# Linear experts spread over three engines, and a gate's reciprocal taken in four parts, in a transformer kernel on one core

## The chip, the cores and the metric

The kernel runs on one NeuronCore of one Trainium2 chip. The metric is the device time of one execution in microseconds (us). A core has TensorE (PE in the rows, its weight loads PEld), VectorE (DVE), ScalarE (ACT), GpSimd (POOL) and SyncE (SP), which here only issues transfers. Each engine runs its own instructions in order, and they meet at semaphores: an instruction can raise one by a count when it ends, and an engine can wait until one has reached a value.

## The reference

The input x is 8 sequences of 512 tokens with 128 channels in float32. Eight layers are added to it one after the other, each on the normalised x: attention with rotated queries, linear experts, an attention with a decay, the same linear experts again, the grouped attention, gated experts, a bilinear attention, and gated experts again. Two of them matter here.

The linear experts (`_L0_ffn_ref`): a router gives each token 8 logits, the best two get a softmax, and the output is the sum over the experts e of `gates[:, e] * ((x @ w_in[e].T) @ w_out[e].T)`. Nothing non-linear stands between the two products.

The grouped attention (`_L1_attn_a_ref`): 8 heads of width 32 over 2 key heads, a plain softmax, and then `out * silu(gate)` before the last projection, with `silu(g) = g / (1 + exp(-g))`. The gate has 256 channels for each token.

## The kernel before

The whole of x stays in SBUF as `core.x` (128 tokens on the partitions, 32 blocks of 128 channels); `core.xT` holds its normalised, transposed form for the next layer. The layers are eight stages, one after the other, each with semaphores of its own. Each works through 8 batches of 512 tokens (TB = 4 blocks of 128). Every stage ends a batch with the same four helpers: `norm_stats` on VectorE (lines 112 to 122), `norm_rstd` on GpSimd (line 127), `norm_apply` on VectorE (line 133, four instructions that write `xn`) and `norm_turn` on TensorE (line 141, four transposes), whose result ScalarE copies to `core.xT`.

**Linear experts** (`stage_ffn` with `hidden` None, from line 1025). At its start TensorE multiplies the two weight matrices of each expert into one, `both` (line 1166), and VectorE works out the router's gates. Then for each batch and each expert `down` (lines 1113 to 1124) makes 4 products of 128x128 into one of two PSUM banks, and `combine` on VectorE (lines 1216 to 1227) adds bank times gate to `core.x`: 4 scalar_tensor_tensor of 128x128 for each of 64 pairs of batch and expert, all on VectorE. TensorE may write a bank once `combine` of two experts before is done. A 128x128 float32 product shows as two matmul instructions, so an expert is 8. After the eighth expert VectorE runs `norm_stats`, waits for GpSimd's `norm_rstd`, runs `norm_apply`, and goes on to the next batch (lines 1236 to 1243); TensorE transposes `xn` behind the second expert of the next batch (`turn`). GpSimd has only `norm_rstd` here, ScalarE only the copy to `core.xT` (line 1184). Six of the eight batches run in a hardware loop (`Fori`, two batches a turn), the first and the last are written out.

**Grouped attention** (`stage_attention` with GROUPED, from line 358). A batch has 4 groups g of 2 heads, a group has 4 steps o, one for each 128 keys. In each step TensorE makes the scores of this step (line 673), the scores of a later unit from which only the row maxima are wanted (line 633, into `max_bank`, of which there is one place), and the product of probabilities and values of an earlier step (line 688). VectorE takes the maxima (`reduce`, line 935), and TensorE may start the scores of the next step only when the reduce is done, since the mask and unit behind them need the bank (`unit_masks` waits for `max_free`). What else happens in a step is laid down by `plan`: at o = 1 VectorE splits the maxima (lines 940 and 942) and takes the finished outputs (lines 956 and 959), at o = 2 it adds the maxima to the queries (line 949, twice). The preparation of the next batch is spread over the steps; its two "gate" items are in step (g, o) = (2, 0) and (2, 1). There TensorE makes the gate's products, ScalarE writes exp(-g) and g to SBUF (lines 776 and 777), and VectorE does this, at the end of step (2, 1), for the whole batch, 128x1024:

```python
nc.vector.tensor_scalar(gate_sig[:, :, :], gate_sig[:, :, :], 1.0, None, ALU.add).then_inc(gate_sum_ready, 1)
dve.wait_ge(gate_sum_ready, b + 1)
nc.vector.reciprocal(gate_sig[:, :, :], gate_sig[:, :, :]).then_inc(gate_recip_ready, 1)
```

GpSimd then multiplies gate and reciprocal (line 861). That product is wanted at the end of the next batch (line 866). The batches 1 to 6 again run in a loop; the gate of batch 0 is prepared ahead of it, and batches 0 to 6 each prepare the next one's.

Of the kernel before, what the change touches and what calls it, by code (L numbers as in the profile page):

```python
# [17 lines left out]
ALU = mybir.AluOpType  # L18
# [3 lines left out]
P = 128  # L22
B, T, C = 8, 512, 128
TB = T // P
# [335 lines left out]
def stage_attention(core, cfg, w, token_rows=None):  # L360
# [14 lines left out]
    BEFORE = len(PREP) + MAX_TILES  # L375
    assert MIDDLE % SPARES == 0 and G * NS % SLOTS == 0 and SLOTS % NP == 0 and NS % SP_ == 0 and NS % MP == 0
# [60 lines left out]
    with ExitStack() as ctx:  # L437
# [391 lines left out]
        def _(pool):  # L829
# [24 lines left out]
            def bank_item(body, n, b, item, place, tile):  # L854
# [34 lines left out]
        def _(dve):  # L889
            def bank_item(body, n, b, item, place, tile):  # L890
# [12 lines left out]
                if what == "gate" and at == 1:  # L903
# [3 lines left out]
                    dve.wait_ge(gate_sum_ready, b + 1)  # L907
                    nc.vector.reciprocal(gate_sig[:, :, :], gate_sig[:, :, :]).then_inc(gate_recip_ready, 1)
# [11 lines left out]
                return 0  # L920

# [103 lines left out]
def stage_ffn(core, w, experts, hidden):  # L1025
# [3 lines left out]
    E = experts  # L1029
    gated = hidden is not None  # L1030
    CHUNKS = -(-hidden // P) if gated else 0
    H = [min(P, hidden - c * P) for c in range(CHUNKS)] if gated else []
    names = ("weights_loaded", "xcur_even", "xcur_odd", "order_ready", "logits_full", "diff_ready", "exp_ready",
             "up_full", "silu_done", "hidden_done", "down_full", "combined", "var_ready", "rstd_ready", "xn_ready",
             "turned", "taken", "mixed_full", "mixed_taken", "router_loaded")
    (weights_loaded, xcur_even, xcur_odd, order_ready, logits_full, diff_ready, exp_ready, up_full, silu_done,
     hidden_done, down_full, combined, var_ready, rstd_ready, xn_ready, turned, taken, mixed_full,
     mixed_taken, router_loaded) = (core.sem(n) for n in names)
    xcur_ready = [xcur_even, xcur_odd]
    route_chain, chain = Count(core.sem("route_chain")), Count(core.sem("ffn_chain"))  # L1040

    with ExitStack() as ctx:
# [3 lines left out]
        N = B * TB  # L1046
# [7 lines left out]
        loads = []  # L1054
        if gated:
            wg, wu, wd = sb("wg", [P, E, hidden]), sb("wu", [P, E, hidden]), sb("wd", [P, E, CHUNKS, C])
            silu, hid = sb("silu", [P, 2, T]), sb("hidden", [P, 2, CHUNKS, T])
            gate_bank, up_bank = core.psum(ctx, "gate_bank", [P, 2, T]), core.psum(ctx, "up_bank", [P, 2, T])
            loads += [(wg[:, :, :], w["wg"].rearrange("e c i -> c e i")), (wu[:, :, :], w["wu"].rearrange("e c i -> c e i"))]
            loads += [(wd[0:H[c], :, c, :], w["wd"][:, c * P:c * P + H[c], :].rearrange("e i c -> i e c")) for c in range(CHUNKS)]  # L1060
        else:
            F = w["w_in"].shape[1] // P
            w_in, w_out, both = sb("w_in", [P, E, F, C]), sb("w_out", [P, E, F, C]), sb("w_both", [P, E, C])
            mixed_bank = core.psum(ctx, "mixed_bank", [P, 2, T])
            loads += [(w_in[:, :, :, :], w["w_in"].rearrange("e (f p) c -> p e f c", p=P)),
                      (w_out[:, :, :, :], w["w_out"].rearrange("e (f p) c -> p e f c", p=P))]
        down_bank = core.psum(ctx, "down_bank", [P, 2, T])
# [3 lines left out]
        def bodies(eng, emit):  # L1071
# [1444 lines left out]
```

## Time and profile before

| | us |
|---|---|
| three runs | 4307.96, 4309.92, 4314.76 |
| median | 4309.92 |
| profiled execution, its own time | 4329.7 |
| its span | 4327.5 |

The profiled execution is one more run, with the profiler on. Its span is the time from the first to the last recorded instruction. The profile lists busy time by engine, windows of time with the clock that TensorE was granted (1.00 is 2.4 GHz, 0.50 is 1.2 GHz), a timeline in which equal instructions in a row are merged into one line with their count (x4), and for each idle time in front of an instruction what ended it, as [2.61 <-DVE xn L133].

### The profile page before, as it was taken

How to read it: one execution, taken by the hardware profiler on the slowest of the kernel's cores; microseconds unless marked ns; L12 is line 12 of the kernel's file. 1: busy time of each engine (PE TensorE's matmuls, PEld its weight loads, DVE VectorE, ACT ScalarE, POOL GpSimd, SP SyncE). 2: the span in 40 equal slices, each digit the busy share in tenths (PEclk: the TensorE clock that was granted, in tenths of full speed). 3: DMA queues.
4: the chain of work that ended last, by engine and by line, in shares of the span. 5: the costliest groups of instructions: out<-in, count | busy, mean ns of one | idle time of the engine just before them, and what ended most of it. 6: DMA issues, size and time to landing. Idle time of an engine off the chain costs nothing. (4 is left out here: it accounts for less than half of the span.)

```text
span 4327.5 us, 71615 instructions
## 1 busy us (share of the span) xinstructions
PE 3556.4 (82%) x22503; PEld 2181.1 (50%) x22546; DVE 3005.1 (69%) x5699; ACT 2410.3 (56%) x4606; POOL 1809.5 (42%) x1726
## 2 busy tenths in 40 slices
PE   3888876799999999999998758898869758888596
PEld 1444455466666666666666643333337513232374
DVE  3666646799898999898999565666543457778533
ACT  1433420699999999999998102333324435556343
POOL 2221100677667767667665023333207611010075
PEclk9988978899999999999999778999979869999698
DMA  2222210111111111111110111212111222121113
GB/s 59 48 45 40 39 47 14 40 25 25 27 23 25 25 25 25 23 25 25 25 22 18 52 50 38 57 40 57 30 51 52 76 55 50 33 55 25 51 52 96
DMA packets 142917, 171.59 MB, mean 40 GB/s; under 512 B 21016, under 2 KB 104156, under 8 KB 142560
## 3 DMA queue, kind: packets, MB, share of 16 engines
q1 hardware_dynamic: 131056, 144.09, 14.1%
q0 software_dynamic: 9216, 18.89, 1.6%
q8 instruction: 198, 3.24, 0.3%
q10 hardware_dynamic: 2304, 4.20, 0.3%
q14 instruction: 143, 1.17, 0.1%
HBM read 86.89 MB, written 36.18 MB: 28 GB/s over the span
## 5 line engine op out<-in xcount | busy, mean ns | idle before, releaser
L796 ACT ACTIVATE probs<-score_bank 128x1024 f32<-128x1024 f32 (+1 forms) x576 | 563.6, 979 | 830.2 <-PE score_bank L673 828.6
L935 DVE TENSOR_REDUCE maxima<-max_bank 128x2 f32<-128x1024 f32 (+2 forms) x576 | 667.5, 1161 | 423.2 <-PE max_bank L633 422.3
L2309 POOL TENSOR_TENSOR g<-knorm,e_tab 128x512 f32<-128x512 f32 (+3 forms) x512 | 450.0, 911 | 378.0 <-ACT knorm L2147 372.1
L688 PE MATMUL out_bank<-probs,v 128*32 128x256 f32 (+2 forms) x4352 | 429.3, 410 | 1.0 <-ACT probs L796 0.6
L673 PE MATMUL score_bank<-q,k 64*128 64x512 bf16 (+2 forms) x1504 | 309.3, 373 | 124.6 <-DVE maxima L935 57.9
L1847 PE MATMUL proj_bank<-xT,pack 128*128 128x512 f32 x768 | 388.2, 615 | 22.3 <-issue 12.3
L633 PE MATMUL max_bank<-k,q 62*128 62x512 bf16 (+3 forms) x1525 | 321.2, 379 | 46.9 <-DMA q<-v_scratch 22.9
L1893 PE MATMUL y_bank<-v,pT 128*128 128x128 f32 x2560 | 333.3, 289 | 29.2 <-ACT scaled L2178 29.2
L127 POOL TENSOR_TENSOR rstd<-var_eps,minus_half 128x4 f32<-128x4 f32 x64 | 67.4, 1054 | 677.1 <-DVE var_eps L122 677.0
L1893 PEld LDWEIGHTS y_bank<-v,pT 128*128 128x128 f32 x2560 | 321.8, 206 | 31.8 <-issue 31.8
L1867 PE MATMUL s_bank<-k,q 128*128 128x512 f32 (+3 forms) x1024 | 299.4, 435 | 5.5 <-POOL q L2291 4.0
L2162 ACT ACTIVATE u<-u,neg_max 128x512 f32<-128x512 f32 (+3 forms) x512 | 281.5, 551 | 1.5
L843 POOL TENSOR_TENSOR parts<-turned 128x512 bf16<-128x512 f32 x40 | 50.8, 1269 | 513.2 <-DVE turned L900 513.2
L673 PEld LDWEIGHTS score_bank<-q,k 64*128 64x128 bf16 (+1 forms) x1536 | 91.4, 96 | 322.6 <-issue 150.5
L2003 DVE SCALAR_TENSOR_TENSOR u<-s_bank,qnorm,vnu 128x512 f32<-128x512 f32 (+3 forms) x512 | 244.9, 538 | 0.0
L1867 PEld LDWEIGHTS s_bank<-k,q 128*128 128x128 f32 x1024 | 185.2, 191 | 110.3 <-issue 64.2
L688 PEld LDWEIGHTS out_bank<-probs,v 128*32 128x32 f32 (+1 forms) x4352 | 107.0, 115 | 234.0 <-issue 221.9
L849 POOL TENSOR_TENSOR parts<-flat,parts 128x512 bf16<-128x512 f32 x56 | 65.4, 1168 | 372.4 <-ACT parts L786 368.1
L2016 DVE TENSOR_REDUCE neg_max<-u 128x1 f32<-128x512 f32 (+3 forms) x512 | 211.4, 472 | 0.1
L1841 PEld LDWEIGHTS proj_bank<-wvo,xT 128*128 128x128 f32 x1024 | 129.5, 198 | 159.0 <-DVE q_parts L1961 107.6
L2010 DVE SCALAR_TENSOR_TENSOR u<-u,coef,l_tab 128x1280 f32<-128x1280 f32 x128 | 207.0, 1617 | 0.0
L1608 DVE COPY xgT<-turn_bank 128x128 f32<-128x128 f32 x144 | 41.9, 291 | 235.5 <-PE turn_bank L1430 235.5
(278 smaller groups left out, 8220.4 us busy)
## 6 DMA issues: line engine op xcount, KB each, us to landing
swapped<-crossed SPq DMA_DIRECT2D x256, 128.0 KB, 2.3
q<-g_scratch SPq DMA_DIRECT2D x96, 128.0 KB, 3.1
xcur<-xT SPq DMA_DIRECT2D x40, 256.0 KB, 2.3
y_all<-expert_rows SPq DMA_DIRECT2D x32, 256.0 KB, 5.7
a_scratch<-parts SPq DMA_DIRECT2D x16, 384.0 KB, 2.5
k<-a_scratch SPq DMA_DIRECT2D x96, 64.0 KB
q<-a_scratch SPq DMA_DIRECT2D x96, 64.0 KB
g_scratch<-parts SPq DMA_DIRECT2D x16, 384.0 KB, 2.5
```

Source lines behind the costliest of these rows:

```text
L633: last = nc.tensor.matmul(bank[:, at:at + cols], q[rows, place, c, h // cfg.lanes, j * P:(j + 1) * P], k[rows, place, c, cfg.khead(h) // c ...
L673: last = nc.tensor.matmul(bank, k[rows, place, c, cfg.khead(h) // cfg.lanes, j * P:(j + 1) * P], q[rows, place, c, h // cfg.lanes, first * ...
L688: last = nc.tensor.matmul(out_bank[ST * r:ST * (r + 1), g % OP, low:high], v[:, place, j, cfg.khead(g * HG + r), :], probs[:, where, r % 2 ...
L796: nc.scalar.activation(probs[:, (g * NS + o) % SLOTS, :, 0:width], score_bank[:, o % SP_, :, 0:width], ACT.Exp, scale=cfg.scale).then_inc( ...
L935: nc.vector.tensor_reduce(out, found, AX_X, ALU.max).then_inc(max_free, 1)
L1847: last = nc.tensor.matmul(out, pack[:, p, PACKED.index(what), :], core.xT[:, b * T:(b + 1) * T], start=True, stop=True)
L1867: last = nc.tensor.matmul(s_place(i), q[:, m % 2, i * P:(i + 1) * P], k[:, m % 4, 0:WIDTH[i]], start=True, stop=True)
L1893: last = nc.tensor.matmul(y_bank[:, i * P:(i + 1) * P], part(pT[:, m % 2], i)[:, j * P:(j + 1) * P], v[:, m % 4, j, :], start=(j == 0), st ...
L2003: nc.vector.scalar_tensor_tensor(part(u[:, m % 4], i), s_place(i), qnorm[:, m % 2, i:i + 1], vnu[:, parity(m), T - WIDTH[i]:T], ALU.add, A ...
L2016: nc.vector.tensor_reduce(neg_max[:, m % 4, i:i + 1], part(u[:, m % 4], i), AX_X, ALU.max, negate=True)\
L2162: nc.scalar.activation(here, here, ACT.Exp, bias=neg_max[:, m % 4, i:i + 1], accum_out=rowsum[:, m % 4, i:i + 1]).then_inc(S["exp_done"], 1)
L2309: last = nc.gpsimd.tensor_tensor(part(g[:, m % 2], i), knorm[:, 0:WIDTH[i]], part(e_tab[:, parity(m)], i), ALU.mult)
```

## The change

Two parts, independent of each other.

**Linear experts.** A function of its own, `stage_linear`, takes the place of `stage_ffn`. VectorE combines the even experts alone. ScalarE takes the odd ones: four activations (Copy, scaled by the gate) from PSUM to `weighed` in SBUF. GpSimd adds the four weighed outputs of a batch with three tensor_tensor of 128x512 into `sums`. VectorE adds `sums` to `core.x` (`add_sums`, one tensor_tensor of 128x512), and `norm_stats` follows. This and `norm_apply` of a batch stand among the combines of the next one: `add_sums` with the statistics behind expert 2, `apply` behind expert 4. The transposes of batch b-1 on TensorE stand behind all eight experts of batch b. `down` has four PSUM banks, two for the even and two for the odd experts. GpSimd runs `rstd` of batch b-1, then the three additions of batch b. All loops are written out.

**Grouped attention.** The sum 1 + exp(-g) stays where it was. The reciprocal is taken in four parts of 128x256, behind the reduce of the steps (2, 2), (2, 3), (3, 0) and (3, 1) and ahead of what else VectorE has in that step. For batch 0, ahead of the loop, the four follow each other at once. GpSimd's product waits for the fourth.

```diff
@@ -373,6 +373,9 @@
     TURNS = G * MAX_TILES
     MIDDLE = len(PREP) + ENDS + TURNS + G - 1
     BEFORE = len(PREP) + MAX_TILES
+    PIECES = [(2, 2), (2, 3), (3, 0), (3, 1)] if cfg.gate else []
+    assert len(PIECES) in (0, TB)
     assert MIDDLE % SPARES == 0 and G * NS % SLOTS == 0 and SLOTS % NP == 0 and NS % SP_ == 0 and NS % MP == 0
 
 
@@ -857,7 +860,7 @@
                     split(body, n, b, tile)
                     return 1
                 if what == "gate" and at == 1:
-                    pool.wait_ge(gate_recip_ready, b + 1)
+                    pool.wait_ge(gate_recip_ready, b * len(PIECES) + len(PIECES))
                     nc.gpsimd.tensor_tensor(gate[:, place], gate[:, place], gate_sig[:, :, :], ALU.mult).then_inc(gate_ready, 1)
                 if what == "turn_out" and at == G - 1 and cfg.gate:
 
@@ -904,8 +907,9 @@
 
                     out_of_bank(dve, body, n)
                     nc.vector.tensor_scalar(gate_sig[:, :, :], gate_sig[:, :, :], 1.0, None, ALU.add).then_inc(gate_sum_ready, 1)
-                    dve.wait_ge(gate_sum_ready, b + 1)
-                    nc.vector.reciprocal(gate_sig[:, :, :], gate_sig[:, :, :]).then_inc(gate_recip_ready, 1)
+                    if isinstance(body, int) and body < 0:
+                        for piece in range(len(PIECES)):
+                            invert(0, piece)
                 if what == "turn_out":
                     take_outputs(bank, nth, b * G + at, at)
                 if what == "project":
@@ -918,6 +922,11 @@
                     chain.at(b * NORM_STEPS)
                     norm_stats(nc, dve, core, chain, b).then_inc(var_ready, 1)
                 return 0
+            def invert(b, piece):
+                dve.wait_ge(gate_sum_ready, b + 1)
+                nc.vector.reciprocal(gate_sig[:, piece, :], gate_sig[:, piece, :]).then_inc(gate_recip_ready, 1)
 
             def apply_norm(b):
                 dve.wait_ge(rstd_ready, b + 1)
@@ -973,6 +982,8 @@
                                 split_maxima(n + 1, (g + 1) % 2)
                         if epilogue and (g, o) == (1, 2):
                             apply_norm(b - 1)
+                        if cfg.gate and prep and (g, o) in PIECES:
+                            invert(b + 1, PIECES.index((g, o)))
                         for index, item in slots[g][o]:
                             if item[0] == "maxima":
                                 add_maxima(b, index, item[1], g1, place1)
...
+def stage_linear(core, w, experts):
...
+    BANKS = 4
+    ODD = range(1, E, 2)
...
+        weighed, sums = sb("weighed", [P, len(ODD), T]), sb("sums", [P, 2, T])
+        down_bank = core.psum(ctx, "down_bank", [P, BANKS, T])
...
+            for b in range(B):
+                if b >= 2:
+                    sp.wait_ge(S["odd_full"], nth(b - 2, E - 1) + 1)
...
+            def rstd(b):
+                pool.wait_ge(S["var_ready"], b + 1)
+                norm_rstd(nc, core).then_inc(S["rstd_ready"], 1)
+            for b in range(B):
+                if b > 0:
+                    rstd(b - 1)
+                for i in range(1, len(ODD)):
+                    pool.wait_ge(S["weighed"], b * len(ODD) + i + 1)
+                    if i == 1 and b >= 2:
+                        pool.wait_ge(S["sums_added"], b - 1)
+                    if i > 1:
+                        pool.wait_ge(S["summed"], b * (len(ODD) - 1) + i - 1)
+                    made = nc.gpsimd.tensor_tensor(sums[:, b % 2, :], weighed[:, 0, :] if i == 1 else sums[:, b % 2, :], weighed[:, i, :], ALU.add)
+                    made.then_inc(S["summed"], 1)
+            rstd(B - 1)
...
+            def down(b, e):
+                bank = e % BANKS
+                if nth(b, e) >= 2:
+                    pe.wait_ge(S["weighed"] if e % 2 else S["combined"], nth(b, e) - 1)
                 for j in range(TB):
+                    last = nc.tensor.matmul(down_bank[:, bank, j * C:(j + 1) * C], xcur[:, b % 2, j * P:(j + 1) * P], both[:, e, :],
+                                            start=True, stop=True)
+                last.then_inc(S["odd_full"] if e % 2 else S["even_full"], 1)
...
             def turn(b):
+                pe.wait_ge(S["xn_ready"], b + 1)
+                if b > 0:
+                    pe.wait_ge(S["taken"], b)
+                norm_turn(nc, core, norm_bank).then_inc(S["turned"], 1)
...
+            for b in range(B):
+                pe.wait_ge(xcur_ready[b % 2], 16 * (b // 2 + 1))
                 for e in range(E):
+                    down(b, e)
+                if b > 0:
+                    turn(b - 1)
             turn(B - 1)
...
+            act.wait_ge(S["gates_ready"], 1)
+            for b in range(B):
+                for i, e in enumerate(ODD):
+                    act.wait_ge(S["odd_full"], nth(b, e) + 1)
+                    if b > 0:
+                        act.wait_ge(S["summed"], (b - 1) * (len(ODD) - 1) + max(i, 1))
+                    for j in range(TB):
+                        n = b * TB + j
+                        last = nc.scalar.activation(weighed[:, i, j * C:(j + 1) * C], down_bank[:, e % BANKS, j * C:(j + 1) * C], ACT.Copy,
+                                                    scale=gates[:, n, e:e + 1])
+                    last.then_inc(S["weighed"], 1)
+                if b > 0:
                     take(b - 1)
             take(B - 1)
...
+            def combine(b, e):
+                dve.wait_ge(S["even_full"], nth(b, e) + 1)
+                if e > 0:
+                    dve.wait_ge(S["combined"], nth(b, e))
+                for j in range(TB):
+                    n = b * TB + j
+                    last = nc.vector.scalar_tensor_tensor(core.x[:, n, :], down_bank[:, e % BANKS, j * C:(j + 1) * C], gates[:, n, e:e + 1],
+                                                          core.x[:, n, :], ALU.mult, ALU.add)
+                last.then_inc(S["combined"], 1)
+            def add_sums(b):
+                dve.wait_ge(S["summed"], (b + 1) * (len(ODD) - 1))
+                dve.wait_ge(S["combined"], nth(b, E - 2) + 1)
+                mine = slice(b * TB, (b + 1) * TB)
+                nc.vector.tensor_tensor(core.x[:, mine, :], sums[:, b % 2, :].rearrange("p (j c) -> p j c", j=TB), core.x[:, mine, :], ALU.add)\
+                  .then_inc(S["sums_added"], 1)
+                dve.wait_ge(S["sums_added"], b + 1)
+                chain.at(b * NORM_STEPS)
+                norm_stats(nc, dve, core, chain, b).then_inc(S["var_ready"], 1)
+            def apply(b):
+                dve.wait_ge(S["rstd_ready"], b + 1)
+                if b > 0:
+                    dve.wait_ge(S["turned"], b)
+                norm_apply(nc, core, b).then_inc(S["xn_ready"], 1)
+            for b in range(B):
+                for e in range(0, E, 2):
+                    combine(b, e)
+                    if b > 0 and e == 2:
+                        add_sums(b - 1)
+                    if b > 0 and e == 4:
+                        apply(b - 1)
+            add_sums(B - 1)
+            apply(B - 1)
```

## Rows read from the trace of the kernel before

**Rows 1.** The profile's page, part 1: busy time by engine, share of the span, instructions.

```profile
PE 3556.4 (82%) x22503; PEld 2181.1 (50%) x22546; DVE 3005.1 (69%) x5699; ACT 2410.3 (56%) x4606; POOL 1809.5 (42%) x1726
```

**Rows 2.** Windows: one linear stage, then one batch of the grouped attention.

```profile
627.00:751.00 124.00, 89.15 (x544) 77.63 (x544) 93.60 (x382) 5.08 (x10) 8.05 (x8) 0.85 0.04 13
2680.00:2753.00 73.00, 63.78 (x295) 26.02 (x296) 46.42 (x65) 22.87 (x29) 23.45 (x18) 0.95 0.17 48
```

**Rows 3.** Timeline of one batch of the first linear stage: start, duration, engine, line.

```profile
699.78 0.29 DVE L114 BATCH_NORM_STATS2 stats<-x 128x6 f32 x1
701.35 1.01 POOL L127 TENSOR_TENSOR rstd<-var_eps,minus_half 128x4 f32<-128x4 f32 x1 [14.44 <-DVE var_eps L122]
702.39 1.11 DVE L133 TENSOR_SCALAR xn<-x,mean_var,rstd 128x128 f32 x4 [1.12 <-POOL rstd L127]
703.42 1.12 DVE L1224 SCALAR_TENSOR_TENSOR x<-down_bank,gates,x 128x128 f32 x4
703.56 0.66 PE L141 MATMUL norm_bank<-ident,xn 128*128 128x128 f32 x4 [2.61 <-DVE xn L133]
704.60 4.56 PE L1123 MATMUL down_bank<-w_both,xcur 128*128 128x128 f32 x24 [0.37 <-DVE x L1224]
710.98 1.12 DVE L1224 SCALAR_TENSOR_TENSOR x<-down_bank,gates,x 128x128 f32 x4 [0.21 <-DVE x L1224]
```

**Rows 4.** Timeline, first and last work of the first linear stage.

```profile
627.35 2.05 PE L1123 MATMUL down_bank<-w_both,xcur 128*128 128x128 f32 x16 [0.36 <-ACT w_both L1178]
629.70 2.35 DVE L1224 SCALAR_TENSOR_TENSOR x<-down_bank,gates,x 128x128 f32<-128x128 f32 x8
749.86 0.59 ACT L1184 COPY xT<-norm_bank 128x512 f32<-128x512 f32 x1 [14.42 <-PE norm_bank L141]
```

**Rows 5.** Windows, TensorE alone: a stretch after a turn in the linear stage.

```profile
719.00:725.00 6.00, 6.00 (x30) 0.51 0.00 0
```

**Rows 6.** Nearest operations to the added ones, in other stages (lines 2318, 2178, 1629).

```profile
L2318 POOL TENSOR_TENSOR x<-x,scaled x128: 1264/1275/2542, 849.2 to 2390.0; 128x512 f32<-128x512 f32 x128
1509.79 1.13 ACT L2178 ACTIVATE scaled<-y_bank,recip 128x128 f32<-128x128 f32 x4
L1629 DVE TENSOR_TENSOR x<-y_all,x x24: 691/691/693, 3436.0 to 4315.9; 128x512 f32<-128x512 f32 x24
```

**Rows 7.** Timeline of the grouped attention where both VectorE and GpSimd work from SBUF.

```profile
2715.13 1.15 POOL L850 TENSOR_TENSOR rest<-flat,parts 128x512 f32<-128x512 f32 x1
2715.59 2.52 DVE L133 TENSOR_SCALAR xn<-x,mean_var,rstd 128x128 f32 x4
2716.36 1.15 POOL L852 TENSOR_TENSOR parts<-rest,parts 128x512 bf16<-128x512 f32 x1
```

**Rows 8.** Timeline, VectorE, grouped attention: the reciprocal and the steps behind it.

```profile
2731.11 6.55 DVE L908 RECIPROCAL gate_sig<-gate_sig 128x1024 f32<-128x1024 f32 x1
2737.58 1.16 DVE L935 TENSOR_REDUCE maxima<-max_bank 128x2 f32<-128x1024 f32 x1
2742.36 1.22 DVE L935 TENSOR_REDUCE maxima<-max_bank 128x2 f32<-128x1024 f32 x1 [2.32 <-PE max_bank L633]
2750.65 0.42 DVE L959 TENSOR_TENSOR y<-spare_banks,recip 128x256 f32<-128x256 f32 x1
2752.14 1.22 DVE L935 TENSOR_REDUCE maxima<-max_bank 128x2 f32<-128x1024 f32 x1 [1.07 <-PE max_bank L633]
2753.48 1.41 DVE L949 SCALAR_TENSOR_TENSOR q<-q,keep,spare_banks 128x512 bf16<-128x512 bf16 x2
2755.44 1.22 DVE L935 TENSOR_REDUCE maxima<-max_bank 128x2 f32<-128x1024 f32 x1 [0.55 <-PE max_bank L633]
2758.66 1.22 DVE L935 TENSOR_REDUCE maxima<-max_bank 128x2 f32<-128x1024 f32 x1 [2.00 <-PE max_bank L633]
```

**Rows 9.** Waits in the grouped attention: us in total, times, longest.

```profile
PE score_bank L673 <- DVE maxima L935: 55.0, 29, 6.7
```

**Rows 10.** A short reciprocal of VectorE: duration min/median/max in ns.

```profile
L1261 DVE RECIPROCAL share<-total x2: 352/352/353, 627.7 to 2430.3; 128x32 f32<-128x32 f32 x2
```

More of the change, by code:

```diff
@@ L1108, in _ @@
+            rstd(B - 1)
         @block.tensor
         def _(pe):
-            def down(b, place, e):
-                if not (isinstance(b, int) and b == 0 and e < 2):
-                    pe.wait_ge(combined, b * E + e - 1)
-                if gated:
-                    pe.wait_ge(hidden_done, (b * E + e + 1) * CHUNKS)
-                for j in range(TB):
-                    out = down_bank[:, e_parity(place, e), j * C:(j + 1) * C]
-                    if gated:
-                        for c in range(CHUNKS):
-                            last = nc.tensor.matmul(out, hid[0:H[c], e_parity(place, e), c, j * P:(j + 1) * P],
-                                                    wd[0:H[c], e, c, :], start=(c == 0), stop=(c == CHUNKS - 1))
-                    else:
-                        last = nc.tensor.matmul(out, xcur[:, place, j * P:(j + 1) * P], both[:, e, :], start=True, stop=True)
-                last.then_inc(down_full, 1)
@@ L1126, in up @@
-            def up(b, place, e):
-                for c in range(CHUNKS):
-                    m = e * CHUNKS + c
-                    if not (isinstance(b, int) and b == 0 and m < 2):
-                        pe.wait_ge(hidden_done, b * E * CHUNKS + m - 1)
-                    cols = slice(c * P, c * P + H[c])
-                    bank = chunk_parity(place, m)
-                    nc.tensor.matmul(gate_bank[0:H[c], bank, :], wg[:, e, cols], xcur[:, place, :], start=True, stop=True)
-                    nc.tensor.matmul(up_bank[0:H[c], bank, :], wu[:, e, cols], xcur[:, place, :],
-                                     start=True, stop=True).then_inc(up_full, 1)
@@ L1161, in _ @@
-            if not gated:
-                for e in range(E):
-                    if e >= 2:
-                        pe.wait_ge(mixed_taken, e - 1)
-                    for f in range(F):
-                        last = nc.tensor.matmul(mixed_bank[:, e % 2, 0:C], w_in[:, e, f, :], w_out[:, e, f, :],
-                                                start=(f == 0), stop=(f == F - 1))
-                    last.then_inc(mixed_full, 1)
-                pe.wait_ge(mixed_taken, E)
-            bodies(pe, body)
+            last.then_inc(S["logits_full"], 1)
@@ new lines, in _ @@
+            pe.wait_ge(S["weights_loaded"], 16 * len(loads))
+            for e in range(E):
+                if e >= 2:
+                    pe.wait_ge(S["mixed_taken"], e - 1)
+                for f in range(F):
+                    last = nc.tensor.matmul(mixed_bank[:, e % 2, 0:C], w_in[:, e, f, :], w_out[:, e, f, :], start=(f == 0), stop=(f == F - 1))
+                last.then_inc(S["mixed_full"], 1)
+            pe.wait_ge(S["mixed_taken"], E)
+            for b in range(B):
+                pe.wait_ge(xcur_ready[b % 2], 16 * (b // 2 + 1))
+                for e in range(E):
+                    down(b, e)
+                if b > 0:
+                    turn(b - 1)
@@ L1174, in _ @@
         def _(act):
-            if not gated:
-                for e in range(E):
-                    act.wait_ge(mixed_full, e + 1)
-                    nc.scalar.copy(both[:, e, :], mixed_bank[:, e % 2, 0:C]).then_inc(mixed_taken, 1)
-            act.wait_ge(diff_ready, 1)
-            nc.scalar.activation(share[:, 1, :], share[:, 1, :], ACT.Exp).then_inc(exp_ready, 1)
-            def take(b):
-                act.wait_ge(turned, b + 1)
-                nc.scalar.copy(core.xT[:, ds(b * T, T)], norm_bank[:, :]).then_inc(taken, 1)
@@ L1186, in body @@
-            def body(b, place, is_first):
-                for m in range(E * CHUNKS):
-                    rows = H[m % CHUNKS]
-                    bank = chunk_parity(place, m)
-                    act.wait_ge(up_full, b * E * CHUNKS + m + 1)
-                    if not (isinstance(b, int) and b == 0 and m < 2):
-                        act.wait_ge(hidden_done, b * E * CHUNKS + m - 1)
-                    nc.scalar.activation(silu[0:rows, bank, :], gate_bank[0:rows, bank, :], ACT.Silu).then_inc(silu_done, 1)
-                    if m == 3 * CHUNKS and not is_first:
-                        take(b - 1)
-                if not gated and not is_first:
+            for e in range(E):
+                act.wait_ge(S["mixed_full"], e + 1)
+                nc.scalar.copy(both[:, e, :], mixed_bank[:, e % 2, 0:C]).then_inc(S["mixed_taken"], 1)
```

137 lines of the change are left out of this document (30 added, 107 removed).

## Prediction

> **What bounds the kernel now.** I read the page's busy times first [rows 1]. No engine is full over the span, so each changed stage has to be read alone, in windows [rows 2]. The first linear stage keeps VectorE busy for 93.6 of 124 us and TensorE for 89, ScalarE and GpSimd for 5 and 8. The timeline says how they meet [rows 3]: a combine (four additions) takes 1.12 us, and after it VectorE pauses for 0.2 us. TensorE keeps two banks ahead of it at most, so the two run at VectorE's pace. Then comes a bare stretch: statistics start at 699.78, GpSimd's rstd at 701.35, xn at 702.39, its end at 703.50; TensorE has idled for 2.61 us when the transposes start. Behind that pause its clock is at the lower of its two levels, 1.2 GHz: 719 to 725 ran at 0.51 [rows 5]. The stage runs from 627.35 to 750.45, 123.1 us [rows 4], 15 us a batch.
>
> The grouped attention is another case. A batch is 73 us, TensorE is busy for 64 of them [rows 2]. It goes in lockstep with VectorE's reduce: in a plain step VectorE is idle for 2.00 us before the next one, in a step o=1 for 1.07, in a step o=2 for 0.55 [rows 8]. At the gate the reciprocal holds VectorE for 6.55 us, and the reduce that was due at about 2731.0 starts at 2737.58 [rows 8]. TensorE's waits for the reduce sum to 55 us, the longest 6.7 [rows 9]; seven batches with some 6.3 each are 44 of them. So this VectorE work is on the path, though VectorE is far from full.
>
> **Part 1, the reciprocals.** *Removed* for each of 7 batches: the reduce starts 6.5 us sooner. The step behind it took 4.78 us (2737.58 to 2742.36) where a like step, o=2 too, takes 3.30 (2752.14 to 2755.44) [rows 8]: 1.5 us for TensorE's lower clock after its idle time, gone with it. Together 8.0. *Added*: the price of a part of 128x256. 1024 elements take 6.55 us [rows 8], 32 take 0.352 [rows 10]; the line through both gives 6.25 ns an element, and 1.75 us for 256. Of that the next instruction hides 0.08 (the reduce starts at 2737.58, the reciprocal ends at 2737.66), and the wait adds about 0.04: 1.7. Steps (2, 3) and (3, 0) are plain, their 2.00 us cover it: nothing; without that cover it would be 1.7 each. In (2, 2) the part stands ahead of the additions to the queries, which then start 1.6 us later (they waited 0.12 for TensorE), against 0.55 of idle time: the next reduce is 1.0 late. In (3, 1) the idle time is 1.07: 0.6 late; the split of the maxima stays ahead of the part, the taking of the outputs (line 959) is late by the same 1.7, and its bank is wanted in the step after. Net 8.0 - 1.6 = 6.4 a batch, 7 x 6.4 = 44.8. Batch 0 pays 4 x 1.75 - 6.55 = 0.5 once: **44 us** gained. GpSimd's product starts some microseconds later than the first reduce would let it, with nothing queued behind it until the next batch's keys: nothing.
> Bounds: a part costs between a quarter of 6.55 (1.64) and that plus the whole short one (2.0); with the latter the two plain steps are just full and the others lose 0.6 more. If the 1.0 us pause in (2, 2) brings the lower clock again, 1.5 more is lost. So 34 to 46 us.
>
> **Part 2, the linear stages.** VectorE's 64 combines become 32. The rest moves: ScalarE's four activations cost 1.13 us an expert [rows 6], 4.5 a batch, GpSimd's addition 1.27 [rows 6], 3.8 a batch; `add_sums` is 0.69 [rows 6]. ScalarE's and GpSimd's sums are far under a batch's time, so the path is a loop over VectorE and TensorE. From the start of the combine of expert 2 of batch b to the same in batch b+1:
> - combine 1.12 and the wait on itself 0.11 (two in 2.35 [rows 4], written out as all of them are now): 1.23
> - add_sums and its wait: 0.79
> - statistics to the start of xn: 702.39 - 699.78 = 2.61 [rows 3]; the combine of expert 4 (1.04 net) is covered by the rstd in it
> - xn: 1.11 if it runs freely [rows 3]
> - to TensorE 0.06, transposes 0.5, experts 0, 1, 2 of the next batch at 0.95 each (16 instructions in 2.05 less the tail [rows 4]), tail and handover 0.25: 3.66. TensorE had to stop at the transposes, because they stand behind expert 7 and wait for xn; VectorE's combines of 6 and 0 lie beside this.
>
> Sum 9.40 us. But xn will not run freely. The row that speaks of it is in the grouped attention [rows 7]: the four instructions took 2.52 us, where they take 1.11 alone. They started at 2715.59 in the middle of a GpSimd operation that ended at 2716.28; the next ran from 2716.36 to 2717.51, and xn ended at 2718.11, 0.60 after it. So each of the first instructions waited for the end of a GpSimd operation and one slipped in between two. In the new stage GpSimd runs rstd and then at once three additions, whose inputs for experts 3, 5 and 7 ScalarE has ready by then or in time (expert 7 is done 4.8 us after the combine of 2 started, ScalarE's part 1.2 later; the third addition is due at 7.3). They start with xn, and hold it three times: 3 x 1.27 + 2 x 0.08 + 0.60 = 4.57 in place of 1.11. I take this end and not the observed 2.52, since three operations stand in the way and not two. The loop is then 12.86, and TensorE idles for 4.4 us before the transposes, longer than the 2.61 that now go ahead of the lower clock.
>
> The Trainium skill says the same in stricter words ("SBUF — State Buffer", Who interferes with whom): a VectorE instruction of this kind and a GpSimd one take a shared port pair for the whole instruction, and who starts first blocks the other. By that rule the outcome hangs on the order: were all four xn instructions ahead of the additions, they would pass in 1.11. The trace agrees as far as it goes, with 2.52 us; which comes first here no row shows.
>
> The clock: at the lower level 30 instructions ran in 6.00 us [rows 5], 1.60 an expert. If it lasts over transposes and three experts, 2.4 us are lost; if half of that stretch, 1.2. I take 1.8: **14.7 us** a loop, against 15 now.
> The stage: start to the first add_sums 11 experts x 0.95 + 0.25 + 1.23 = 11.9; six loops 88.2; the last one without transposes and experts 0.79 + 2.61 + 4.57 + 1.1 = 9.1; the end 0.79 + 2.61 + 1.11 + 1.2 + 0.59 [rows 3, 4] = 6.3. Sum 115.5, against 123.1: 7.6, twice about **15 us**. The transfers of xT keep a batch of lead, as before: nothing. That the code is written out takes 0.1 us off a combine and is in the sum; what fetching longer code costs no row shows, I bound it by 0 and 3 us and take 0.
> Bounds: held, no clock lost: 12.86, 104.5 us a stage, 37 us for both; the lower clock over all of the stretch: 15.3, 119, 8 us.
>
> **Sum.** 44 + 15 = 59. The profiled execution's 4329.7 would become 4271. It is 19.8 above the median of the three runs; from that the forecast is 4309.9 - 59 = **4251 us**, by the bounds 4227 to 4268.
>
> **The rivals.**
> 1. *xn is not held* (its instructions get in front, or the additions come later). For it: the order is close, rstd's end releases both. Against it: GpSimd needs no new signal to go on, VectorE waits for one. Loop 9.40, TensorE idles for 1.3 us only, stage 11.9 + 56.4 + 5.6 + 6.3 = 80, 86 us for both, 4180 us. Chance 0.13. Held as long as the row shows, 2.5, it would be about 4225; this is within my range.
> 2. *The parts give the gate's time back*: the reduces behind all four are late by the bound's price and TensorE's clock falls in each; 25 us are left of 44, 4270 us. For it: the lockstep has no slack but the idle times. Against it: 2.00 is more than 1.7. Chance 0.10.
> 3. *Slower*: the addition itself is held by VectorE's instructions as they are by it. Its longest record is 2.54 us [rows 6]. 2 x 7 x 3 = 42 additions lie on the path; each microsecond more costs 42. From 1.27 + 59/42 = 2.7 us an addition it decides, and at 2.9 the time is 0.2% over the one before: 4320 us. Even the longest record does not reach it (1.27 more each, 4304 us). Chance 0.04.
>
> The forecast has 0.73. Range 4215 to 4272: it leaves out rival 1, rival 3 and a little. Around 0.2% (8.6 us) is what a measurement of this kernel can tell from no change. Faster by more: 0.95; within: 0.02; slower: 0.03, both from rival 3 and the worst of 2.
>
> **What would show it.** In the changed profile: line 133 in the linear stages at about 4.6 us for four, ending 0.6 us after GpSimd's third addition; TensorE idle about 4.4 us before the transposes and at 0.50 behind them; statistics 14 to 15 us apart. Freely running xn would prove rival 1. In the grouped attention four reciprocals of 1.75 us, reduces 3.2 us apart around (2, 3) and (3, 0), 4.3 after (2, 2), 3.9 after (3, 1), a batch of 66 us instead of 73. I am wrong if the stages of the linear experts take under 100 us or over 123, or if a batch of the grouped attention takes over 69.

## The result and the profile after

The changed kernel took 4192.9 us (median of four runs, 4181.57 to 4205.42) against 4308.94 (four runs, 4300.59 to 4314.76): ratio 0.9733, 95% interval 0.9701 to 0.9765, 116 us less. The forecast was 59 us less, and the time lies below the whole range, 4215 to 4272. The profiled execution took 4194.15 us, its span is 4192.4, that of before 4327.5 [rows 1 has its busy times].

```profile
PE 3473.8 (83%) x22503; PEld 2134.0 (51%) x22546; DVE 2952.7 (70%) x5483; ACT 2481.8 (59%) x4862; POOL 1870.3 (45%) x1774
```

The stages' lengths, from the first transfer of one stage to that of the next, in the two profiled executions:

| stage | before | after | difference |
|---|---|---|---|
| linear, first / second | 152.6 / 153.5 | 122.5 / 121.8 | -30.1 / -31.7 |
| decay (not touched) | 1650.8 | 1630.3 | -20.5 |
| grouped attention | 636.1 | 585.7 | -50.4 |

These are 132.7 of the 135.1 us between the two spans. The other four stages, which the edit does not touch, have the rest.

**The linear stage.** It now runs from 628.52 (first product) to 723.24 (end of the last copy): 94.7 us, against 123.1 [rows 4]. Windows of all engines over it, to be held against [rows 2]:

```profile
628.00:724.00 96.00, 68.21 (x546) 66.07 (x544) 75.03 (x262) 41.57 (x138) 39.25 (x34) 0.92 0.05 17
```

TensorE's busy time fell from 89 to 68 us for the same products. A part of it is the clock, 0.92 against 0.85. Another part is that the experts now follow each other without a pause. In before most experts stood alone, and one of 8 instructions that stands alone shows as 1.16 us; in a row eight experts take 7.31 us, 0.91 each:

```profile
699.79 1.16 PE L1123 MATMUL down_bank<-w_both,xcur 128*128 128x128 f32 x8 [0.18 <-DVE x L1224]
```

One loop on the timeline of after:

```profile
685.19 1.12 DVE L1204 SCALAR_TENSOR_TENSOR x<-down_bank,gates,x 128x128 f32<-128x128 f32 x4 [0.66 <-PE down_bank L1118]
686.23 0.68 DVE L1212 TENSOR_TENSOR x<-sums,x 128x512 f32<-128x512 f32 x1
686.95 0.29 DVE L114 BATCH_NORM_STATS2 stats<-x 128x6 f32<-128x128 f32 x1
688.35 1.13 DVE L1204 SCALAR_TENSOR_TENSOR x<-down_bank,gates,x 128x128 f32<-128x128 f32 x4
688.52 1.02 POOL L127 TENSOR_TENSOR rstd<-var_eps,minus_half 128x4 f32<-128x4 f32 x1 [5.62 <-DVE var_eps L122]
689.51 1.26 POOL L1107 TENSOR_TENSOR sums<-weighed 128x512 f32<-128x512 f32 x1
689.57 3.00 DVE L133 TENSOR_SCALAR xn<-x,mean_var,rstd 128x128 f32<-128x128 f32 x4
690.92 2.78 POOL L1107 TENSOR_TENSOR sums<-sums,weighed 128x512 f32<-128x512 f32 x2
692.63 0.66 PE L141 MATMUL norm_bank<-ident,xn 128*128 128x128 f32 x4 [3.01 <-DVE xn L133]
696.00 1.13 DVE L1204 SCALAR_TENSOR_TENSOR x<-down_bank,gates,x 128x128 f32<-128x128 f32 x4 [0.66 <-PE down_bank L1118]
```

The chain is the one of the prediction: combine of expert 2, `add_sums`, statistics, rstd, xn, transposes, three experts, combine. The additions begin 0.06 us ahead of xn and hold it, but for 3.00 us in all and not 4.57. The first addition ends at 690.77 (689.51 + 1.26) and the second starts at 690.92. The batch before shows what goes on in such a gap, with its xn instructions one by one (its additions start at 678.70, 680.11 and 681.57):

```profile
678.76 1.28 DVE L133 TENSOR_SCALAR xn<-x,mean_var,rstd 128x128 f32<-128x128 f32 x1
679.97 0.34 DVE L133 TENSOR_SCALAR xn<-x,mean_var,rstd 128x128 f32<-128x128 f32 x1
680.11 1.32 POOL L1107 TENSOR_TENSOR sums<-sums,weighed 128x512 f32<-128x512 f32 x1
680.22 1.28 DVE L133 TENSOR_SCALAR xn<-x,mean_var,rstd 128x128 f32<-128x128 f32 x1
```

The first xn instruction is held until 680.04, 0.08 us after the addition beside it has ended, and the second passes in its usual 0.34. The third is held by the second addition, and the fourth passes again. So two of the four get done at each gap of 0.14 to 0.15 us, and the third addition holds none. The loop is 10.81 us: 1.04 + 0.72 + 2.62 + 3.00 + 0.06 + 3.37.

Not every loop is that short. TensorE's instructions behind the transposes:

```profile
669.37 0.66 PE L141 MATMUL norm_bank<-ident,xn 128*128 128x128 f32 x4 [3.02 <-DVE xn L133]
669.86 8.94 PE L1118 MATMUL down_bank<-w_both,xcur 128*128 128x128 f32 x64
681.82 0.66 PE L141 MATMUL norm_bank<-ident,xn 128*128 128x128 f32 x4 [3.01 <-DVE xn L133]
```

Eight experts take 8.94 us here and 7.31 after other transposes. The pause ahead of them is the same, 3.0 us, but the granted clock is not:

```profile
670.00:673.00 3.00, 3.00 (x18) 0.54 0.00 0
682.00:685.00 3.00, 3.00 (x29) 1.00 0.02 5
```

(One window of TensorE alone behind each pause; 0.54 is the level of 1.2 GHz.) The transposes start at 646.09, 658.55, 669.37, 681.82, 692.63, 703.44 and 715.88: three loops of 12.45 us and three of 10.81, mean 11.63.

**The grouped attention.** VectorE from the gate's sum on, to be held against [rows 8]:

```profile
2644.47 1.22 DVE L944 TENSOR_REDUCE maxima<-max_bank 128x2 f32<-128x1024 f32 x1
2645.61 1.74 DVE L929 RECIPROCAL gate_sig<-gate_sig 128x256 f32<-128x256 f32 x1
2647.27 1.31 DVE L958 SCALAR_TENSOR_TENSOR q<-q,keep,spare_banks 128x512 bf16<-128x512 bf16 x2
2648.49 1.22 DVE L944 TENSOR_REDUCE maxima<-max_bank 128x2 f32<-128x1024 f32 x1
2649.63 1.74 DVE L929 RECIPROCAL gate_sig<-gate_sig 128x256 f32<-128x256 f32 x1
2651.71 1.23 DVE L944 TENSOR_REDUCE maxima<-max_bank 128x2 f32<-128x1024 f32 x1 [0.34 <-PE max_bank L636]
2654.94 1.23 DVE L944 TENSOR_REDUCE maxima<-max_bank 128x2 f32<-128x1024 f32 x1 [0.34 <-PE max_bank L636]
2656.51 1.75 DVE L929 RECIPROCAL gate_sig<-gate_sig 128x256 f32<-128x256 f32 x1
2658.69 1.21 DVE L944 TENSOR_REDUCE maxima<-max_bank 128x2 f32<-128x1024 f32 x1
```

From reduce to reduce: 4.02, 3.22, 3.23 and 3.75 us. In the two middle steps idle time is left (0.34); in the first and the last there is none, and they are 0.7 and 0.4 us longer than the same steps of before (3.30 and 3.33). A batch takes 65.65 us (reduce at 2604.14 to 2669.79) against 72.6. TensorE's waits for the reduce fell from 55.0 us with a longest of 6.7 [rows 9] to 20.4 with a longest of 1.4:

```profile
PE score_bank L676 <- DVE maxima L944: 20.4, 38, 1.4
```

### The profile page after: what moved, and what is told of

Same layout as the page of the kernel before. It is cut to its first block and busy times, and to the rows that moved or that the text cites. A ratio compares the mean times of both kernels' runs of the same rounds, so it can differ in the third digit from the quotient of the medians.

```text
span 4192.4 us, 70939 instructions
## 1 busy us (share of the span) xinstructions
PE 3473.8 (83%) x22503; PEld 2134.0 (51%) x22546; DVE 2952.7 (70%) x5483; ACT 2481.8 (59%) x4862; POOL 1870.3 (45%) x1774
## 5 line engine op out<-in xcount | busy, mean ns | idle before, releaser
L1857 PE MATMUL y_bank<-v,pT 128*128 128x128 f32 x2560 | 319.5, 282 | 29.1 <-ACT scaled L2142 29.1
L1857 PEld LDWEIGHTS y_bank<-v,pT 128*128 128x128 f32 x2560 | 308.2, 199 | 31.7 <-issue 31.7
L1345 POOL DMA_INDIRECT xg<-token_rows,read_row x144 | 139.8, 971 | 145.2 <-DVE write_row L1560 102.0
```

The source lines that it names most:

```text
L1857: last = nc.tensor.matmul(y_bank[:, i * P:(i + 1) * P], part(pT[:, m % 2], i)[:, j * P:(j + 1) * P], v[:, m % 4, j, :], start=(j == 0), st ...
```

## The experiments

In all diffs below, "-" is the changed kernel, except where before is named.

**One part at a time.** The linear part with the reciprocal left whole, and before with the reciprocal in four.

```diff
 (e1_linear_only)
-                        for piece in range(len(PIECES)):
-                            invert(0, piece)
+                    dve.wait_ge(gate_sum_ready, b + 1)
+                    nc.vector.reciprocal(gate_sig[:, :, :], gate_sig[:, :, :]).then_inc(gate_recip_ready, 1)
 (e2_gate_only, against before)
+    PIECES = [(2, 2), (2, 3), (3, 0), (3, 1)] if cfg.gate else []
+                        if cfg.gate and prep and (g, o) in PIECES:
+                            invert(b + 1, PIECES.index((g, o)))
```

> The new linear stage alone, the gate's reciprocal in one piece as before. My theory from the changed kernel's trace: the two linear stages give 62 us and nothing else depends on them, so the time is about 4309 - 62 = 4247 us. Rival: a part of the gain of these stages is taken by the attention behind them or was only the slow profiled execution of before: then under 50 us.

> The old linear stage, the reciprocal in four parts. My theory: 7 us for each of seven batches, about 4309 - 50 = 4259 us; each batch of the grouped attention takes 65.6 us. Rival: the two parts of the change work on each other (clock), then this and the other part alone do not add up to 116 us.

Measured beside before at 4311.63: linear part alone 4257.92, ratio 0.9871 [0.9847, 0.9895], 54 us; gate part alone 4259.74, ratio 0.988 [0.9859, 0.9901], 52 us. The sum, 106, is near the 116 of both. So the gate part is as forecast or a little more (44), and the linear part is the one that was mis-sized (15). The linear part alone brought 8 us less than the 62 expected. Its profile shows what the clock can take back. Its first linear stage took 122.7 us, about as in the changed kernel. In the second, of 134.2 us, the lower clock reached every loop, behind the same pause, and that is 12 us:

```profile
2417.06 1.11 PE L141 MATMUL norm_bank<-ident,xn 128*128 128x128 f32 x4 [3.01 <-DVE xn L133]
2417.97 9.65 PE L1115 MATMUL down_bank<-w_both,xcur 128*128 128x128 f32 x64
```

The transposes themselves take 1.11 us there instead of 0.66.

**Take the additions away from beside xn.** In GpSimd's loop the additions of a batch begin once xn of the batch before is written.

```diff
             for b in range(B):
                 if b > 0:
                     rstd(b - 1)
+                if b > 0:
+                    pool.wait_ge(S["xn_ready"], b)
                 for i in range(1, len(ODD)):
```

> The changed kernel, but GpSimd begins the additions of a batch only when VectorE has finished the four xn instructions of the batch before. My theory (xn is held by the additions): xn takes 1.11 us in place of 3.00, TensorE idles for about 1.1 us before the transposes in place of 3.0 and never falls to the lower clock, the loop is 8.9 us in place of 10.8 or 12.4; about 2.7 us for each of 12 loops, 33 us, so 4160 us. Rival (xn is slow for a reason of its own, or the additions come too late for add_sums): no change or slower, 4193 to 4210 us.

Measured: 4159.4 us (4148.96 to 4168.2), ratio 0.9647 [0.9619, 0.9675], 34 us under the changed kernel's median (43 under that of its second measurement, below). The timeline of this kernel's first linear stage:

```profile
685.53 1.12 DVE L133 TENSOR_SCALAR xn<-x,mean_var,rstd 128x128 f32<-128x128 f32 x4
686.70 0.66 PE L141 MATMUL norm_bank<-ident,xn 128*128 128x128 f32 x4 [1.13 <-DVE xn L133]
686.72 1.27 POOL L1109 TENSOR_TENSOR sums<-weighed 128x512 f32<-128x512 f32 x1 [1.23 <-DVE xn L133]
695.63 0.66 PE L141 MATMUL norm_bank<-ident,xn 128*128 128x128 f32 x4 [1.13 <-DVE xn L133]
```

xn runs freely, TensorE's pause is 1.13 us, and the loop is 8.93 (transposes at 686.70 and 695.63). That is 1.9 below the changed kernel's full-clock loop, which is what xn gave back. The clock did not fall behind any of these pauses: eight experts take 7.31 us in all loops of both linear stages, which last 108.6 and 108.4 us. So moving three additions by 1.2 us is worth 1.9 a loop directly and up to 0.8 through the clock. It has a price at the end of a stage. There no combines of a next batch lie beside the additions, and from the seventh transposes to the last it is 8.66 us (695.63 to 704.29) against 5.63 (715.88 to 721.51). The two stages together are 27 us shorter; the other 7 of the 34 lie in stages that this edit does not touch.

**Shorten the gap between the additions.** The first addition waits for what the second one needs too, so that the second has nothing left to wait for but the first.

```diff
                 for i in range(1, len(ODD)):
-                    pool.wait_ge(S["weighed"], b * len(ODD) + i + 1)
+                    if i != 2:
+                        pool.wait_ge(S["weighed"], b * len(ODD) + max(i, 2) + 1)
```

> The changed kernel, but GpSimd waits for the third weighed output ahead of the first addition, so that the second addition has one wait in front of it and not two, and the gap between the first two additions shrinks from 0.15 us to about 0.08. My theory (the number of xn instructions that pass depends on the gap: one in 0.08 us, two in 0.15): xn takes about 4.4 us in place of 3.0, held by all three additions; the loop grows by 1.4 us or more, 12 loops, 17 us or more: 4210 us. Rival (two of them always pass between additions): xn stays at 3.0 us and the time at 4193 us.

```profile
689.14 1.26 POOL L1108 TENSOR_TENSOR sums<-weighed 128x512 f32<-128x512 f32 x1
689.20 4.08 DVE L133 TENSOR_SCALAR xn<-x,mean_var,rstd 128x128 f32<-128x128 f32 x4
690.48 2.72 POOL L1108 TENSOR_TENSOR sums<-sums,weighed 128x512 f32<-128x512 f32 x2
693.34 0.65 PE L141 MATMUL norm_bank<-ident,xn 128*128 128x128 f32 x4 [4.10 <-DVE xn L133]
693.83 6.37 PE L1119 MATMUL down_bank<-w_both,xcur 128*128 128x128 f32 x41
```

Measured: 4222.4 us (4219.73 to 4224.59), ratio 0.9794 [0.9774, 0.9815]. The gap between the first two additions is now 0.08 us (690.40 to 690.48) and xn takes 4.08. Only the first xn instruction gets done in it: the second shows as 690.40 to 691.82, held by the second addition. The gap behind that one is still 0.14 (691.74 to 691.88), and there two get done, as in the changed kernel. The loop is 13.53, and behind this pause of 4.1 us the clock fell in every one. This is nearly the kernel that the prediction reckoned with: xn 4.57, lower clock in each loop, 14.7. That 0.07 us in GpSimd's queue, between additions that nothing was waiting for yet, cost 20 to 30 us of the kernel (against the two measurements of the changed one). I expected 4210.

**How much of the time is the clock's own scatter.** The changed kernel once more.

> The changed kernel as it is, once more, to have a second trace of it and a base on the same chip. My theory: TensorE's clock behind the 3.0 us of idle time falls or does not by its timing alone, so a linear stage has anything from none to seven loops with the lower clock (12.4 to 13.6 us a loop in place of 10.8); the time is 4180 to 4210 us and the two linear stages of this trace differ in it from the first trace. Rival: the pattern is fixed by the program, three slow loops in the first stage and two in the second, as in the first trace.

Measured: 4202.76 us (4181.67 to 4219.2, six runs), ratio 0.9755 [0.9726, 0.9784]. The intervals of the two measurements overlap. In its first linear stage the eight experts of the loops took 8.94, 7.31, 7.31, 8.94, 9.65 and 9.69 us, where the first profile has 8.71, 7.31, 8.94, 7.31, 7.31 and 8.94. In the second linear stage both profiles have the same row, 8.94, 7.31, 7.31, 8.94, 7.31 and 7.31. So the rival fell for the first stage and holds for the second: the same program can draw the lower clock in other loops, but often draws it in every third one. Over the profiles of the kernels with this linear stage it lasts between 121.7 (here) and 134.2 us (e1), and the loops differ in nothing but the clock.

**Put the pieces elsewhere.** First the fix above with the last part moved from step (3, 1) to (3, 3); then two parts of 128x512 in the two middle steps, without the fix.

```diff
 (e6_best)
+    PIECES = [(2, 2), (2, 3), (3, 0), (3, 3)] if cfg.gate else []
 (e7_two_halves)
+    PIECES = [(2, 3), (3, 0)] if cfg.gate else []
+                nc.vector.reciprocal(gate_sig[:, 2 * piece:2 * piece + 2, :], gate_sig[:, 2 * piece:2 * piece + 2, :]).then_inc(gate_recip_ready, 1)
```

> The additions begin after xn, as in the third experiment, and the fourth part of the reciprocal moves from step (3, 1) to (3, 3), a plain step with 2.0 us of idle time. My theory: no stage with a lower clock in the linear stages, 4159 us as there, less 0.4 us for each of seven batches, about 4156 us, and less scatter than the changed kernel has. Rival: the part in (3, 3) delays GpSimd's product and with it something in the next batch: no gain or a loss against 4159.

> The changed kernel with the reciprocal in two parts of 128x512 at the plain steps (2, 3) and (3, 0). My theory (a part costs what it exceeds the step's idle time): a part takes 3.3 us net against 2.0 us of idle time, so each of the two steps is 1.3 us longer (4.5 us), 2.6 us a batch in place of the 1.1 that four parts cost: 1.5 x 7 = 10 us slower than the changed kernel, 4203 us. Rival (a cost by each part, wait and restart of TensorE): two parts are cheaper than four, 4190 us or less.

e6: 4165.42 us (4158.91 to 4170.02), ratio 0.9664 [0.9644, 0.9684]. The grouped attention lasts 583.0 us against 585.5 with only the fix, and step (3, 1) is back at 3.33. A gain of 2.5 us is below what the runs can tell: the median is 6 us above that of the fix alone, and the intervals overlap. These two kernels are the fastest here.

e7: 4210.48 us (4202.64 to 4220.68), ratio 0.9762 [0.9739, 0.9785]. Its VectorE rows:

```profile
2667.78 1.23 DVE L944 TENSOR_REDUCE maxima<-max_bank 128x2 f32<-128x1024 f32 x1 [0.55 <-PE max_bank L636]
2668.92 3.34 DVE L929 RECIPROCAL gate_sig<-gate_sig 128x512 f32<-128x512 f32 x1
2672.18 1.16 DVE L944 TENSOR_REDUCE maxima<-max_bank 128x2 f32<-128x1024 f32 x1
2676.51 1.16 DVE L944 TENSOR_REDUCE maxima<-max_bank 128x2 f32<-128x1024 f32 x1
```

A part of 3.34 us makes each of its two steps 4.40 and 4.33 us, 1.1 over a plain 3.22 each, and the stage 591.6 us against 585.8 in the changed kernel's second profile: 5.8 us (expected: 10). Two parts cost more than four, so the price is not one for each part: a long operation costs what it exceeds the step's idle time by.

**The decay stage.** It is not touched and yet took 1650.8 us before and 1630.3 after. Two kernels were to tell whether that comes with the code form of the stage in front of it: before once more, and before with the batches of the linear stages written out (against before):

```diff
-            emit(0, 0, True)
-            with eng.Fori(0, (B - 2) // 2) as i:
-                emit(i * 2 + 1, 1, False)
-                emit(i * 2 + 2, 0, False)
-            emit(B - 1, 1, False)
+            for b in range(B):
+                emit(b, b % 2, b == 0)
```

> The kernel before once more, one look, for the length of the decay attention, which the change does not touch: 1650.8 us in the first trace of before, 1630.3 in the changed kernel's. My theory: that difference is the scatter of TensorE's clock from one execution to the next, and this trace shows 1630 to 1650. Rival: the new linear stage in front of it makes it 20 us shorter, then this trace shows 1650 again.

> The kernel before, with the batches of the two linear stages (and of the gated one) written out one by one instead of a loop over pairs; nothing else. Theory: the combine's wait on itself falls by about 0.1 us (1.12 to 1.04 a combine), VectorE sets the pace of those stages, so 64 combines x 0.08 = 5 us a linear stage: 153 to 148 from its first DMA to the next stage's, both together 10 us; the decay stage behind it is as before, 1641 to 1651, because its shortening (to 1630-1637) came with the shared experts; time ratio about 0.997. Rival: the decay stage's 10 us came with the written-out code of the stage in front of it: then it takes 1630-1637 here too, and the time ratio is about 0.995. Second rival: longer code has a fetch cost: the stages gain nothing or lose, ratio 1.000 or over.

Before again: one run, 4317.23 us, decay stage 1644.1. Written out: 4306.04 us, ratio 0.9983 [0.997, 0.9996]; linear stages 149.0 and 148.0, 3.6 and 5.5 us shorter, as expected; decay stage 1643.6. So the written-out code is not its cause. The line that differs is a product on TensorE, with the same 2560 instructions: 333.3 us before, 330.0 in e8, 333.2 in e9; 319.5 after, 320.1 in e3. A part of the difference is the clock again. Before (first fence) and after (second), TensorE on the timeline:

```profile
1336.30 2.40 PE L1893 MATMUL y_bank<-v,pT 128*128 128x128 f32 x20
1349.39 4.10 PE L1893 MATMUL y_bank<-v,pT 128*128 128x128 f32 x20 [1.85 <-ACT scaled L2178]
```

```profile
1107.75 2.40 PE L1857 MATMUL y_bank<-v,pT 128*128 128x128 f32 x20
1120.82 4.09 PE L1857 MATMUL y_bank<-v,pT 128*128 128x128 f32 x20 [1.83 <-ACT scaled L2142]
```

Once a head TensorE pauses for 1.8 us, and some of these pauses (and some of about 2.3 us for the next head's first products) are followed by a short stretch at 0.50, which costs 1.7 us. Counted over the middle of the stage in windows of 3 us, a granted clock under 0.97 came in 18 such stretches before, 15 in e8 and 16 in e9, and in 9 after, 9 in e3, 7 in e6, 11 in e1 and e5; but also in only 10 in e2, which has the old linear stage. (18 - 9) x 1.7 is 15 of the 20.5 us. That the clock falls there is shown by these rows. What makes it fall behind one pause and not behind the next is not.

The other part is the meeting of VectorE and GpSimd once more, at `l_tab`, once a head. Before (first fence) and after (second):

```profile
1372.76 1.63 DVE L2042 SCALAR_TENSOR_TENSOR l_tab<-lnv,lnv_coef,mask 128x512 f32<-128x512 f32 x1 [1.98 <-ACT lnv L2214]
1372.81 1.04 POOL L2334 TENSOR_TENSOR angle<-steps,omega 128x512 f32<-128x512 f32 x1
1375.21 1.04 PE L1841 MATMUL proj_bank<-wvo,xT 128*128 x7 [2.91 <-DVE q_parts L1961]
```

```profile
1144.16 0.75 DVE L2006 SCALAR_TENSOR_TENSOR l_tab<-lnv,lnv_coef,mask 128x512 f32<-128x512 f32 x1 [1.96 <-ACT lnv L2178]
1144.27 1.54 POOL L2298 TENSOR_TENSOR angle<-steps,omega 128x512 f32<-128x512 f32 x1
1145.72 1.04 PE L1805 MATMUL proj_bank<-wvo,xT 128*128 x7 [2.02 <-DVE q_parts L1925]
```

Where GpSimd's record starts 0.05 us or less behind VectorE's, VectorE is nearly always the one held (about 1.6 us in place of 0.75), and TensorE's pause ahead of the products with `wvo` is 2.9 us. Where it starts 0.07 or more behind, GpSimd is nearly always the one held (1.5 to 1.6 us in place of 1.04), and the pause is 2.0. VectorE was held in 10 of the 16 heads before and in 6 each of e8, e9 and e2, but in 1 after and in 0 to 4 in the other six kernels. So this term goes with the old or the new linear stage in front, though nothing here shows how, and (10 - 1) x 0.9 is 8 us. The two terms overlap, since the lower clock stood behind 7 of the ten pauses of 2.9 us before, and together they are somewhat more than the 20.5.

## Why the prediction was wrong

**Gate part: right.** Each of its steps is in the profile: parts of 1.74 (1.75), the steps behind them 4.02 (4.3), 3.22 and 3.23 (3.2) and 3.75 (3.9), a batch of 65.65 (66). 7.0 us a batch instead of 6.4, 49 us instead of 44; the 50.4 of the stage and the 52 of e2 agree.

**Linear part: mechanism right, two sizes wrong.** The loop's path, the hold of xn by GpSimd's additions and the lower clock behind the pause were all there. The terms of one loop, in us:

| term | predicted | measured |
|---|---|---|
| combine and wait | 1.23 | 1.04 |
| `add_sums` | 0.79 | 0.72 |
| statistics to xn | 2.61 | 2.62 |
| xn, held | 4.57 | 3.00 |
| transposes to the next combine | 3.66 | 0.06 + 3.37 |
| lower clock | 1.8 | 0.8 (about 1.6 in three of six) |
| sum | 14.7 | 11.63 |

The step that failed is "3 x 1.27 + 2 x 0.08 + 0.60 = 4.57 [...] I take this end and not the observed 2.52, since three operations stand in the way and not two". It took over from the grouped attention that one xn instruction passes in a gap, without asking whether the gap is the same: there it is 0.08 us [rows 7], here 0.15, and two pass. e4 closed the first gap to 0.08 and xn went to 4.08, so the count of instructions through a gap is what mis-sized this term. It is below 4.57 even then, for two reasons: the second gap stayed at 0.14, and the 0.60 taken from [rows 7] is the time of two instructions behind the last GpSimd operation, where by the prediction's own count of one a gap only one of the four would be left, 0.34 and a sum of 4.3. The rival's clause, "held as long as the row shows, 2.5, about 4225", was nearer.

The second failure is the clock: 1.8 us was charged to every loop, from a window behind one pause [rows 5]. Before's own trace already had a pause of the same 2.61 us (transposes at 644.15) with the full clock behind it:

```profile
645.00:648.00 3.00, 2.44 (x17) 1.00 0.03 5
```

Three of the six loops of the first stage of after drew the lower clock and two of the second, at about 1.6 each. In e3 none did, in e4 and in one stage of e1 all did. Together the terms are 3.07 x 6 = 18.4 us a stage, and the last batches some 2 more: 94.7 instead of 115.5. For both stages this is 42 of the 57 us that were missing; the gate part's 5 and the decay stage's 10 (1641 to 1651 with the old linear stage, 1630 to 1638 with the new one) are the rest. I had no term for the decay stage, and an untouched stage whose length can vary by 10 to 20 us should have widened the range.

**The rivals.** Rival 1 (xn not held) did not happen, but e3 made it happen. Its linear stage is 79.7 us from the first product to the last copy (626.33 to 706.02), where it said 80. The time is 4159 us, where it said 4180; the gate's and the decay stage's terms are most of the difference. Rival 2 (parts give time back) fell: the four parts cost 1.1 us a batch together. Rival 3 (additions of 2.7 us and more) fell: they take 1.26 for one and 2.78 for two beside VectorE. The Trainium skill's rule ("SBUF — State Buffer", Who interferes with whom), that the port is held for a whole instruction and who starts first blocks the other, is borne out by these runs in the main. An xn instruction behind an addition shows as 1.28 us instead of 0.34, and in the decay stage either engine was the one held, by an order of hundredths of a microsecond. The order does not decide all: in the linear stage an addition that starts 0.14 us behind an xn instruction takes 1.32 instead of 1.26, so it lost little. e3 does not test the order, since there the two do not overlap.

## What to carry to other kernels

Where VectorE works from SBUF on the path, look at what GpSimd does beside it, and let GpSimd start after it, not with it: one wait in its queue was worth 34 us here, more than the 15 that the whole new linear stage had been forecast to bring. Look too at what then ends later; here the end of each stage came 3 us later. A pause of TensorE should be priced twice, for itself and for the products behind it; in these kernels the clock never fell behind one of 1.1 us in the linear stages, behind 1.8 to 3.0 us in some cases, and behind 4.1 us in all. A long operation whose result is not wanted soon can be cut into parts that fit the idle time of the steps, and then costs only what exceeds it.

## What the hardware did that I had not expected

- Two xn instructions of 0.34 us pass between two GpSimd operations that are 0.15 us apart; where they are 0.08 us apart, one did ([rows 7], e4).
- Which of two instructions of VectorE and GpSimd is held was decided in the decay stage by about 0.06 us in their starts, and the loser took 0.5 to 0.9 us longer.
- The same pause, 3.0 us, in the same program, is followed by the full clock or by 1.2 GHz, from loop to loop and from run to run. A stage's length scatters by 10% with it (121.7 to 134.2), and six runs of the whole kernel ranged over 0.9% (4181.67 to 4219.2).
- With a pause of 1.13 us no loop of either linear stage lost the clock (e3, e6).
